# A graph network on one core: second mean square of the last attention layer without TensorE, beta added on VectorE, and an earlier ring store

## The diff under test

In the nodes and the sums stage of layer 2, the transposes of `y` and the four matmuls of its mean square are gone. ACT squares `y` where it lies (128 rows x 4 x 128), DVE sums each row with one `tensor_reduce`, and the factor 1/128 goes into the scale of ACT's square root. In the sums stage the addition of beta to the residual rows moves from GpSimd to DVE. In the dense stage the store of a ring buffer is issued one group behind its gather, where it was three.

```diff
@@ slot_gathers (dense stage)
-        lag = UN - 1
+        lag = 1
@@ phase_gat_nodes, tensor
-                    if live(k, u, 4, DG) and last_layer:
-                        w = u % 2
-                        pe.wait_ge(s["dve_h"], i - 3)
-                        wait(pe, s["act_qy"], i - 5)
-                        for j in range(G4):
-                            t = nc.tensor.transpose(p_y[:, w, j * D:(j + 1) * D], y[:, u, j, :], self.ident[:])
-                        t.then_inc(s["pe_y"], 1)
-                    if live(k, u, 5, DG) and last_layer:
-                        w = (u - 5) % 2
-                        pe.wait_ge(s["act_qy"], i - 4)
-                        wait(pe, s["act_sd2"], i - 5)
-                        self.mean_squares(p_r, sqy[:, w]).then_inc(s["pe_ss"], 1)
@@ phase_gat_nodes, scalar
-                    if live(k, u, 4, DG) and last_layer:
-                        w = u % 2
-                        act.wait_ge(s["pe_y"], i - 3)
-                        wait(act, s["pe_ss"], i - 5)
-                        nc.scalar.activation(sqy[:, w], p_y[:, w], ACT.Square).then_inc(s["act_qy"], 1)
+                    if live(k, u, 3, DG) and last_layer:
+                        w = (u - 3) % UN
+                        act.wait_ge(s["dve_h"], i - 2)
+                        wait(act, s["dve_ss"], i - 4)
+                        nc.scalar.activation(sqy[:, w % 2], y[:, w], ACT.Square).then_inc(s["act_qy"], 1)
...
-                        nc.scalar.activation(sd2[:, w], p_r[:, 0:G4], ACT.Sqrt, bias=self.eps[:]).then_inc(s["act_sd2"], 1)
+                        nc.scalar.activation(sd2[:, w], ssy[:, w], ACT.Sqrt, bias=self.eps[:], scale=1.0 / D).then_inc(s["act_sd2"], 1)
@@ phase_gat_nodes, vector
+                    if live(k, u, 4, DG) and last_layer:
+                        dve.wait_ge(s["act_qy"], i - 3)
+                        wait(dve, s["act_sd2"], i - 4 - UN + 1)
+                        nc.vector.tensor_reduce(ssy[:, u], sqy[:, u % 2], AXX, ALU.add).then_inc(s["dve_ss"], 1)
@@ phase_gat_sums: the same three edits, and
@@ gpsimd
-                        if live(k, u, 3, AG):
-                            w = (u - 3) % UN
-                            pool.wait_ge(arrivedx[w], 16 * (k + (u - 3) // UN + 1))
-                            nc.gpsimd.tensor_tensor(x3[:, w], x3[:, w], self.each(self.bet[:]), ALU.add).then_inc(s["pool_z"], 1)
@@ vector
-                            dve.wait_ge(s["pool_z"], i - 2)
+                            dve.wait_ge(arrivedx[w], 16 * (k + (u - 3) // UN + 1))
+                            nc.vector.tensor_tensor(x3[:, w], x3[:, w], self.each(self.bet[:]), ALU.add).then_inc(s["dve_x3"], 1)
                             wait(dve, s["act_res"], i - 3 - UN + 1)
-                            self.hold(dve, (s["dve_inv"], i - 2))
+                            self.hold(dve, (s["dve_inv"], i - 2), (s["dve_x3"], i - 2))
```

More of the change, by code:

```diff
@@ L1885, in phase_gat_nodes @@
             sd = sb("sd", [128, UN, G4]); inv = sb("inv", [128, UN, G4])
-            p_t = ps("p_t", (128, 2, 512)); p_q = ps("p_q"); p_r = ps("p_r")
+            p_t = ps("p_t", (128, 2, 512)); p_q = ps("p_q")
             arrived = [sem(f"arrived{u}") for u in range(UN)]
@@ L1892, in phase_gat_nodes @@
                 x3 = sb("x3", [128, UN, G4, D]); y = sb("y", [128, UN, G4, D]); res = sb("res", [128, UN, G4, D])
-                sqy = sb("sqy", [D, 2, GN]); sd2 = sb("sd2", [128, UN, G4]); inv2 = sb("inv2", [128, UN, G4])
-                p_h = ps("p_h", (128, 2, 512)); p_y = ps("p_y", (128, 2, 512))
+                sqy = sb("sqy", [128, 2, G4, D]); ssy = sb("ssy", [128, UN, G4]); sd2 = sb("sd2", [128, UN, G4]); inv2 = sb("inv2", [128, UN, G4])
+                p_h = ps("p_h", (128, 2, 512))
                 arrivedx = [sem(f"arrivedx{u}") for u in range(UN)]
-                names += ["dve_x3", "pe_y", "act_qy", "pe_ss", "act_sd2", "dve_inv2", "act_res", "dve_res"]
+                names += ["dve_x3", "act_qy", "dve_ss", "act_sd2", "dve_inv2", "act_res", "dve_res"]
             else:
@@ L1960, in step @@
                         self.mean_squares(p_q, sq[:, w]).then_inc(s["pe_h"], 1)
-                    if live(k, u, 4, DG) and last_layer:
-                        w = u % 2
-                        pe.wait_ge(s["dve_h"], i - 3)
-                        wait(pe, s["act_qy"], i - 5)
-                        for j in range(G4):
-                            t = nc.tensor.transpose(p_y[:, w, j * D:(j + 1) * D], y[:, u, j, :], self.ident[:])
-                        t.then_inc(s["pe_y"], 1)
-                    if live(k, u, 5, DG) and last_layer:
-                        w = (u - 5) % 2
-                        pe.wait_ge(s["act_qy"], i - 4)
-                        wait(pe, s["act_sd2"], i - 5)
-                        self.mean_squares(p_r, sqy[:, w]).then_inc(s["pe_ss"], 1)
-                steps(pe, DG, 5 if last_layer else 2, step, 3)
+                steps(pe, DG, 2, step, 3)
             @block.scalar
@@ L1990, in step @@
                         nc.scalar.activation(sd[:, w], p_q[:, 0:G4], ACT.Sqrt, bias=self.eps[:]).then_inc(s["act_sd"], 1)
-                    if live(k, u, 4, DG) and last_layer:
-                        w = u % 2
-                        act.wait_ge(s["pe_y"], i - 3)
-                        wait(act, s["pe_ss"], i - 5)
-                        nc.scalar.activation(sqy[:, w], p_y[:, w], ACT.Square).then_inc(s["act_qy"], 1)
+                    if live(k, u, 3, DG) and last_layer:
[3 more added lines that the diff above has]
+                        nc.scalar.activation(sqy[:, w % 2], y[:, w], ACT.Square).then_inc(s["act_qy"], 1)
                     if live(k, u, 5, DG) and last_layer:
                         w = (u - 5) % UN
-                        act.wait_ge(s["pe_ss"], i - 4)
+                        act.wait_ge(s["dve_ss"], i - 4)
                         wait(act, s["dve_res"], i - 5 - UN + 1)
-                        nc.scalar.activation(sd2[:, w], p_r[:, 0:G4], ACT.Sqrt, bias=self.eps[:]).then_inc(s["act_sd2"], 1)
+                        nc.scalar.activation(sd2[:, w], ssy[:, w], ACT.Sqrt, bias=self.eps[:], scale=1.0 / D).then_inc(s["act_sd2"], 1)
                     if live(k, u, 6, DG) and last_layer:
@@ L2220, in phase_gat_sums @@
                 x3 = sb("x3", [128, UN, G4, D]); y = sb("y", [128, UN, G4, D]); res = sb("res", [128, UN, G4, D])
-                sqy = sb("sqy", [D, 2, GN]); sd2 = sb("sd2", [128, UN, G4]); inv2 = sb("inv2", [128, UN, G4])
+                sqy = sb("sqy", [128, 2, G4, D]); ssy = sb("ssy", [128, UN, G4]); sd2 = sb("sd2", [128, UN, G4]); inv2 = sb("inv2", [128, UN, G4])
                 stage = sb("stage", [128, UN, G4], I32)
-                p_h = ps("p_h", (128, 2, 512)); p_y = ps("p_y", (128, 2, 512))
+                p_h = ps("p_h", (128, 2, 512))
                 arrivedx = [sem(f"arrivedx{u}") for u in range(UN)]
-                names += ["pool_z", "pe_y", "act_qy", "pe_ss", "act_sd2", "dve_inv2", "act_res", "staged"]
+                names += ["dve_x3", "act_qy", "dve_ss", "act_sd2", "dve_inv2", "act_res", "staged"]
             else:
@@ L2305, in step @@
                         self.mean_squares(p_q, sq[:, w]).then_inc(s["pe_h"], 1)
[L2306 to L2319, removed]
+                steps(pe, AG, 3, step, 3)
             @block.scalar
@@ L2343, in step @@
                         nc.scalar.activation(self.att_s[:, bass.ds((i - 4) * G4, G4), :], hn[:, u, :, D:D + 3], ACT.Copy).then_inc(s["act_att"], 1)
[L2344 to L2348, removed]
+                    if live(k, u, 4, AG) and last_layer:
+                        act.wait_ge(s["dve_h"], i - 3)
+                        wait(act, s["dve_ss"], i - 5)
+                        nc.scalar.activation(sqy[:, u % 2], y[:, u], ACT.Square).then_inc(s["act_qy"], 1)
                     if live(k, u, 6, AG) and last_layer:
                         w = (u - 6) % UN
-                        act.wait_ge(s["pe_ss"], i - 5)
+                        act.wait_ge(s["dve_ss"], i - 5)
                         wait(act, s["dve_inv2"], i - 6 - UN + 1)
-                        nc.scalar.activation(sd2[:, w], p_r[:, 0:G4], ACT.Sqrt, bias=self.eps[:]).then_inc(s["act_sd2"], 1)
+                        nc.scalar.activation(sd2[:, w], ssy[:, w], ACT.Sqrt, bias=self.eps[:], scale=1.0 / D).then_inc(s["act_sd2"], 1)
                     if live(k, u, 7, AG) and last_layer:
@@ L2406, in step @@
                             self.gat_rows_out(hn[:, w], p_h[:, w % 2], inv[:, w]).then_inc(s["dve_h"], 1)
+                    if live(k, u, 5, AG) and last_layer:
+                        w = (u - 5) % UN
+                        dve.wait_ge(s["act_qy"], i - 4)
+                        wait(dve, s["act_sd2"], i - 5 - UN + 1)
+                        nc.vector.tensor_reduce(ssy[:, w], sqy[:, w % 2], AXX, ALU.add).then_inc(s["dve_ss"], 1)
                     if live(k, u, 6, AG) and last_layer:
```

## What the kernel has to compute

```python
def layer(h_in, p):
    h = h_in @ Wl
    a = (h @ asl)[src_f] + (h @ adl)[dst_f] + ea_f @ (Wel @ ael)
    a = jnp.where(a > 0, a, 0.2 * a)
    alpha = segment_softmax(a, dst_f)            # in short
    out = segment_sum(h[src_f] * alpha[:, None], dst_f) + bl
    mu, var = out.mean(-1, keepdims=True), out.var(-1, keepdims=True)
    return (out - mu) * rsqrt(var + 1e-05) * gl + bel
x = _layernorm(x + scan(layer, x), axis=-1)      # three layers
```

## Baseline

| what | value |
| --- | --- |
| time, three executions | 5358.41, 5391.6, 5398.69 us |
| the profiled execution, its time | 5368.48 us |
| its span in the profile | 5366.8 us |
| mean granted TensorE clock | 0.777 of full speed |
| busy: PE, PE weight loads | 3551.7 us (66%), 2716.4 us (51%) |
| busy: VectorE (DVE), ScalarE (ACT), GpSimd (POOL) | 2561.3 (48%), 2479.5 (46%), 2378.7 us (44%) |
| DMA | 677.97 MB, 126 GB/s on average |

### One profiled run, no edit

How to read it: one execution, slowest core, us unless ns; L and a number is a source line. 1 busy time by engine, 2 the same in 40 slices (tenths; PEclk the granted TensorE clock), 3 DMA queues, 4 the chain that set the end, 5 groups by cost and what they waited for, 6 DMA issues and landing times. The chain is left out here.

```text
span 5366.8 us, 87571 instructions
## 1 busy us (share of the span) xinstructions
PE 3551.7 (66%) x20707; PEld 2716.4 (51%) x20707; DVE 2561.3 (48%) x9508; ACT 2479.5 (46%) x6301; POOL 2378.7 (44%) x2826
## 2 busy tenths in 40 slices
PE   2119987899688799687676129661096721798786
PEld 1005554455444466343565029661096720798785
DVE  1007765688433355698565004680045910466642
ACT  0007765688222355465354017570065810586664
POOL 4765566500672554575654740007600067000576
PEclk6559987899787788899788559795598965798655
DMA  2225564343343333344345237452275632465432
GB/s 60 55 64 185 187 149 90 105 144 140 108 111 84 82 101 99 103 157 143 119 155 150 65 77 247 154 185 72 56 228 164 198 97 54 153 229 169 129 118 69
DMA packets 426877, 677.97 MB, mean 126 GB/s; under 512 B 80997, under 2 KB 161406, under 8 KB 426744
## 3 DMA queue, kind: packets, MB, share of 16 engines
q1 hardware_dynamic: 352344, 554.56, 32.8%
q0 software_dynamic: 74400, 121.87, 9.6%
HBM read 384.90 MB, written 295.47 MB: 127 GB/s over the span
## 5 line engine op out<-in xcount | busy, mean ns | idle before, releaser
L535 POOL DMA_INDIRECT msgs<-t_gat,row_i x600 | 568.3, 947 | 1122.3 <-POOLq L123 929.5
L1651 PE MATMUL n_p_q<-mean_col,n_sq 128*128 128x1 f32 x2352 | 298.5, 248 | 502.9 <-issue 433.1
L1651 PEld LDWEIGHTS n_p_q<-mean_col,n_sq 128*128 128x128 f32 x2352 | 305.1, 202 | 509.8 <-issue 509.8
L2019 DVE RECIPROCAL n_inv<-n_sd 128x4 f32<-128x4 f32 x294 | 51.9, 176 | 976.9 <-issue 653.3
L1990 ACT ACTIVATE n_sd<-n_p_q,eps 128x4 f32<-128x4 f32 x294 | 77.5, 264 | 680.8 <-DMA t_gat<-gc_h 418.2
L721 PE MATMUL de_p_o<-wc,de_hh 128*128 128x128 f32 x1568 | 231.2, 295 | 102.7 <-DVE de_r L863 102.4
L1984 ACT ACTIVATE n_nt<-n_p_t,cxt 128x512 f32<-128x512 f32 x294 | 200.7, 683 | 208.2 <-PE n_p_t L1946 53.5
L1644 PE MATMUL n_p_h<-wx,n_nt 128*128 128x132 f32 x1568 | 225.3, 290 | 84.8 <-issue 53.4
L527 POOL DMA_INDIRECT de_g_ring<-in_x,de_g_stage_x x200 | 196.1, 980 | 174.3 <-DMA t_xd<-de_g_ring 121.9
L721 PEld LDWEIGHTS de_p_o<-wc,de_hh 128*128 128x128 f32 x1568 | 212.1, 210 | 113.4 <-issue 108.5
L527 POOL DMA_INDIRECT g_ring<-t_h,g_g_stage x200 | 195.1, 975 | 163.5 <-PE g_p_s L916 109.1
(11 more groups left out here) (400 smaller groups left out, 10287.6 us busy)
## 6 DMA issues: line engine op xcount, KB each, us to landing
n_h<-t_gat SPq DMA_DIRECT2D x294, 264.0 KB
t_gat<-n_hn SPq DMA_DIRECT2D x196, 264.0 KB
t_x<-de_x SPq DMA_DIRECT2D x196, 256.0 KB
a_h<-t_gat SPq DMA_DIRECT2D x150, 264.0 KB
t_gat<-a_hn SPq DMA_DIRECT2D x100, 264.0 KB
t_gat<-de_h SPq DMA_DIRECT2D x98, 264.0 KB
g_xd<-t_xd SPq DMA_DIRECT2D x100, 256.0 KB
n_x<-t_x SPq DMA_DIRECT2D x98, 256.0 KB
```

Source lines behind the costliest of these rows:

```text
L535: self.nc.gpsimd.indirect_dma_start(out=self.msgs[:, c, 0:width], out_offset=None, in_=table, in_offset=bass.IndirectOffsetOnAxis(ap=idx[: ...
L1651: last = self.nc.tensor.matmul(p_q[:, j:j + 1], sq[:, j * D:(j + 1) * D], self.mean_col[:], start=True, stop=True)
```

## On the chip

The kernel now needs 1.0% more time.

The changed kernel takes 5428.96 us (median of 15 executions, 5391.49 to 5460.48) against 5377.11 us of the kernel before on the same chip (median of 15, 5323.49 to 5401.30): a ratio of 1.0101, 95% interval [1.0071, 1.0132]. It is slower by one per cent, where about 1.4% faster was forecast.

A forecast was written before the change was run, and what follows sets the result against it. The prediction took GpSimd to bound the sums stage and TensorE the nodes stage; about 52 and 22 us, with nothing for the dense stage, made about 74 us off 5391.6: 5318 us, 8 times in 10 between 5255 and 5385.

The forecast's parts named there:

- The dense stage: Ring stores in the dense stage: most of GpSimd's 121.9 us of waits should go, but nothing was counted for it.
- The rival: Dense stage: a ring without pauses keeps dense work nearly still, losing some 200 us, about 5520 us; slower by over 1% 0.12.
- The nodes stage: Nodes stage: full TensorE loses 12 of 32 records a group, 3.45 us becomes 3.2, about 22 us less over 90 groups.
- The clock that TensorE was granted: Nodes stage: a lower clock on a TensorE no longer full could take part of the 22 us; no size given.
- The sums stage: Sums stage: beta's addition leaves GpSimd, whose period falls from 7.14 to near 5.95 us; 45 groups give about 52 us.

## Looking back

### Why the prediction was wrong: GpSimd's waits were what the dense work lived on

The main cause of the loss is the one line that stores the ring's buffers one group behind. It takes out GpSimd's 121.9 us of waits for ring stores, and with them the pauses of 2.3 us and more between its groups of gathers; while GpSimd issues gathers without a pause, the engines of the dense stage all but stand still. From 430 to 640 us they ran 243 matmul records instead of 1005, the dense stage ended 144 us later (its last transposes at 1486.3 us instead of 1342.1), and that outweighs the 66 us that the rest of the change won. With that line alone in the kernel before, the time rose by 150 us (5457.12 to 5607.15 us); with that line alone taken back, it fell to 0.9868 of the kernel before. With the store left one group behind and a wait of the old length put in its place the loss was gone too (0.9886), so it is the pause and not the order of the store.

Point by point:

- The dense stage. The prediction said: most of the 121.9 us should go, but GpSimd ends at 1046 us and the dense work only near 1342, "so I count nothing for it". This is the step that failed. The waits did go, and an engine that is off the path was counted as free. But its waits set the pace at which it issued transfers, and that pace set the speed of the path: the term that was set to nothing measured 144 us. Counted in groups of the dense work in the traces (by the starts of VectorE's residual addition), 24 were done between 400 and 630 us before and 5 after. Up to the end of GpSimd's scatters in the kernel before (1046 us) the changed kernel is 18 groups behind, 64 against 46, and at 8.28 us a group that is 149 us.
- The rival. The prediction named this very stall as the strongest way to a slower kernel, from the rows that showed 156 records in 230 us ahead of 400 us, and gave slower a chance of 0.12. It sized it at some 200 us; it was 144. What it lacked was a reason why the stall in the rows ended near 400 us: the ring's first store wait stands at 349 us, and the stall ended some 50 us behind it, while the resident gathers ahead of it have no waits. That was to be seen in the trace of before and was worth more than 0.12. Why the pauses took some 50 us to work is not shown.
- The nodes stage. Forecast: about 22 us less, by 3.45 us a group falling to 3.2. Measured: 22.6 us less; the median distance of two groups went from 3.46 to 3.25 us. VectorE became as busy as TensorE (85.59 and 85.04 of 100 us), with the row sum at 676 ns where 0.65 us was assumed. The clock that TensorE was granted fell from 1.00 to 0.84 in this stretch, as the prediction feared; what that cost is not shown. From 4740 to 5040 us TensorE waited 47.2 us for VectorE's `y`, and ScalarE 25.3 us for TensorE's mean square.
- The sums stage. Forecast: 52 us less, GpSimd's period falling from 7.14 to 5.95 us. Measured: 43.6 us to the stage's end. The mechanism is right and the size a little high: GpSimd's period fell to 6.03 us in the median and 6.13 us on average (7.13 and 7.04 before), since its scatters took 203.4 us instead of 197.4 and some groups are longer. Its waits for ScalarE's scaled rows add up to 38.5 us instead of 7.5, but 35.7 us of them is the one wait ahead of its first scatter.

The sum of the two stages, 66 us, was forecast as 74; without the one line in the dense stage the forecast of about 1.4% faster would have stood, as the run with the line taken back shows (1.3% faster, interval 0.5 to 2.2%).

### What to carry to other kernels

An engine off the critical path is not free to be made faster: ask what its waits were doing for the others. Here a GpSimd that issues gathers back to back all but stops work that takes no data from them, and two additions in a scratch buffer behind every four gathers (about 2 us) bring that work to speed; put between the resident gathers ahead of a ring with its old waits, with the changes to the two last stages kept, they took the time from 0.9868 to 0.9549 of the kernel before.

Where a trace shows a stall that ends, find what ended it before a change to that very place is priced at nothing.

The nodes stage of the kernel before has the same picture, with TensorE busy for 30.17 of 245 us from 4325 to 4570 us while GpSimd gathers 200 chunks; spacing those gathers was not tried.

### What the runs showed of the hardware

Gathers by GpSimd at 1.25 to 1.3 us each without a pause held up TensorE, ScalarE and VectorE at once, with 10 to 20 us at a time that the profile puts down to nothing. It is how densely they are issued that does it: neither their bytes (a quarter of them did not lift it, 191 records against 243) nor GpSimd being busy (180.38 us busy with additions between the gathers, 968 records).

Where the line lies is not shown. GpSimd's index scatters behind the ring are nearly as dense, four in 6.1 us with 1.15 us between the groups in which only two copies run (at the ring it is 0.94 us, 0.58 of it the issue of the store), and beside them the dense work is slowed but doesn't stand still: in the kernel after TensorE ran 870 matmul records from 700 to 938 us, and 1273 from 960 to 1200 us, when GpSimd was through. The scatters move 4 bytes a row and write to DRAM, so their kind may count as well as their spacing.

It is not that SyncE's stores are slow. From the packets of both traces, the time from the issue of each 128 KB store of `h1` to the end of its last packet, worked out for stores issued in three stretches:

```
issued at (us)    before: stores, median us    after: stores, median us
60 to 330           4   1.44                     4   1.48
400 to 630         24   1.45                     6   1.43
1046 to 1500       33   1.36                    50   1.35
```

A store lands in 1.43 us in the stall and in 1.35 us without it; there are only fewer of them. The Trainium skill, page "DMA: Bandwidth & Descriptors", section "Queues, rings and completion order", says that each DMA engine goes round between the queues it has work for, packet by packet. By that rule SyncE's transfers take turns with GpSimd's and don't queue behind all of them, and the trace agrees, with the 1.43 us of the stall.

Nor does a lock between two engines explain it by itself. The Trainium skill, page "SBUF — State Buffer", section "SBUF: two separate sides", knows of one contention between engines, the port pair that VectorE and GpSimd share, and says that TensorE and ScalarE never wait on anyone there. By that rule such a lock could hold VectorE, but not the other two; here TensorE waited 48.0 us in three waits and ScalarE 51.1 us in eight for nothing that the profile shows. No run tests the lock alone.

TensorE's clock is no part of it either. In the run with the ring's lag alone changed the granted clock was 1.00, the higher of its two levels, from 60 to 430 us, and TensorE ran 92 matmul records in the first 140 us, as many as in the changed kernel at 0.52.

Another rival is the loading of code, since the stall lies in the part of the stage whose code is written out group by group ahead of its loop. The traces speak against it as far as they record it. From 400 to 640 us the kernel after shows 7 packets of code, each done in 1.2 us or less, against 38 pauses of over 5 us between two instructions of TensorE, ScalarE or VectorE; the kernel before, at speed, shows 11 packets and 4 such pauses in the same time.

What the engines wait for in the stall stays open: the profile has no event for it, and no run here took it apart further than to the rate at which GpSimd issues gathers.
